# Two graph layers on one core: the first batch's h1 turned by TensorE, small weight loads moved behind the adjacency, and eight slots for the turned attention weights of the last two batches

## The diff under test

In the first batch x is loaded in two halves; h1 stays in float32, is turned by 16 transposes of TensorE into `mix_ps` and `hw_ps`, and is then split by ScalarE and VectorE. The loads of w1, a, bias and beta move from ScalarE's queue to SyncE's, behind the four adjacency loads. For batches 6 and 7 each tile of p has a slot of its own; the four added slots lie in buffers of h1, which are free after the last `project_0`. Most calls in the written order of every engine move, in the loop body too; the excerpt shows those around the start and some of TensorE's.

```diff
+        spare_hi = [part[:, i * NT:(i + 1) * NT] for part in (h1T_hi, h1T_lo) for i in range(2)]
+        spare_lo = [h1_f32[:].bitcast(F16)...[:, i] for i in range(2)]
+        spare_lo += [part[:]... for part in (h1_hi, h1_lo)]
...
+        def slot_of(s, t):
+            return t if s >= B - 2 else t % RING
...
+        def first_bank(k):
+            return (mix_ps, hw_ps)[k][:].rearrange("p b h -> p (b h)")
...
         def _(sp):
-            sp.dma_start(xin[:, 0], x_rows[0]).then_inc(x_loaded[0], 16)
+            sp.dma_start(xin[:, 0, 0:TK], x_rows[0][:, 0:TK]).then_inc(x_first, 16)
+            sp.dma_start(xin[:, 0, TK:NT], x_rows[0][:, TK:NT]).then_inc(x_loaded[0], 16)
             for cut in range(ADJ_CUTS):
                 sp.dma_start(adj_rows[...], adj_tiles[...]).then_inc(adj_loaded[cut], 16)
+            sp.dma_start(w1_raw, ...).then_inc(small_loaded, 16)
+            sp.dma_start(a_rows, ...broadcast_to([P, 2, C])).then_inc(small_loaded, 16)
+            sp.dma_start(bias_rows, ...broadcast_to([P, C])).then_inc(small_loaded, 16)
+            sp.dma_start(beta_col[:], ...).then_inc(small_loaded, 16)
             sp.dma_start(xin[:, 1], x_rows[1]).then_inc(x_loaded[1], 16)
...
             def turn_p_hi(b, s, q, t):
-                r = t % RING
-                wait_first(sp, att_done, NT * b + t + 1 - RING)
+                r = slot_of(s, t)
+                if s == B - 1:
+                    sp.wait_ge(att_done, NT * (B - 2) + t + 1)
+                elif r < RING:
+                    wait_first(sp, att_done, NT * b + t + 1 - RING)
+                else:
+                    sp.wait_ge(g0_done, PAIRS * B)
                 wait_first(sp, p_hi_made, NT * b + t + 1)
-                sp.dma_start_transpose(pT_hi[:, r], p_hi[:, t % 2]).then_inc(pT_hi_landed[r], 16)
+                sp.dma_start_transpose(slot_hi(r), p_hi[:, t % 2]).then_inc(pT_hi_landed[r], 16)
...
-            turn_h1_hi(0, 0, 0, 0)
-            turn_h1_lo(0, 0, 0, 0)
-            turn_h1_lo(0, 0, 0, 1)
-            turn_h1_hi(0, 0, 0, 1)
...
+            def hi_h1T(bb, s, q, k):                                   # ScalarE
+                act.wait_ge(h1_turned, k + 1)
+                act.activation(h1T_hi[:, halves(k)]..., first_bank(k), ACT.Copy).then_inc(h1T_hi_made, 1)
...
+            def lo_h1T(bb, s, q, k):                                   # VectorE
+                dve.wait_ge(h1T_hi_made, k + 1)
+                dve.tensor_tensor(h1T_lo[:, halves(k)]..., first_bank(k), h1T_hi[:, halves(k)]...,
+                                  ALU.subtract).then_inc(h1T_split, 1)
...
+            def turn_h1(bb, s, q, k):                                  # TensorE
+                if k == 0:
+                    pe.wait_ge(consts, 4)
+                for i in range(TK):
+                    pe.wait_ge(h1_made, TK * k + i + 1)
+                    for c in range(CT):
+                        mm = pe.transpose(first_bank(k)[:, (i * CT + c) * P:(i * CT + c + 1) * P],
+                                          h1_rows(s, k)[:, i, c * P:(c + 1) * P], ident[:])
+                mm.then_inc(h1_turned, 1)
...
+            turn_h1(0, 0, 0, 0)
             turn_adj(0, 0, 0, 0)
+            turn_h1(0, 0, 0, 1)
             turn_adj(0, 0, 0, 1)
+            project_0(0, 0, 0, 0)
             turn_adj(0, 0, 0, 2)
             turn_adj(0, 0, 0, 3)
+            project_0(0, 0, 0, 1)
+            project_0(0, 0, 0, 2)
             turn_adj(0, 0, 0, 4)
-            project_0(0, 0, 0, 0)
-            project_0(0, 0, 0, 1)
+            project_0(0, 0, 0, 3)
             turn_adj(0, 0, 0, 5)
-            project_0(0, 0, 0, 2)
-            project_0(0, 0, 0, 3)
             mix(0, 0, 0, 0)
+            turn_adj(0, 0, 0, 6)
             mix(0, 0, 0, 1)
-            turn_adj(0, 0, 0, 6)
             turn_adj(0, 0, 0, 7)
...
             stats_1(0, 0, 0, 0)                                        # VectorE
             stats_1(0, 0, 0, 1)
             degree(0, 0, 0, 0)
+            degree(0, 0, 0, 1)
+            lo_w0(0, 0, 0)
             scale_adj(0, 0, 0, 0)
-            lo_w0(0, 0, 0)
             scale_adj(0, 0, 0, 1)
-            degree(0, 0, 0, 1)
+            scale_adj(0, 0, 0, 2)
             degree(0, 0, 0, 2)
-            scale_adj(0, 0, 0, 2)
             scale_adj(0, 0, 0, 3)
+            lo_h1T(0, 0, 0, 0)
+            degree(0, 0, 0, 3)
             lo_adjT(0, 0, 0, 0)
-            degree(0, 0, 0, 3)
+            lo_h1T(0, 0, 0, 1)
             lo_adjT(0, 0, 0, 1)
```

More of the change, by code:

```diff
@@ L115, in two_layers @@
         adj_scaled = score
+        spare_hi = [part[:, i * NT:(i + 1) * NT] for part in (h1T_hi, h1T_lo) for i in range(2)]
+        spare_lo = [h1_f32[:].bitcast(F16).rearrange("p t c -> p (t c)").rearrange("p (u j i) -> p u j i", u=2, j=NT)[:, i] for i in range(2)]
+        spare_lo += [part[:].rearrange("p t c -> p (t c)").rearrange("p (j i) -> p j i", j=NT) for part in (h1_hi, h1_lo)]
         hw_ps = ctx.enter_context(nc.psum_tensor("hw_ps", [P, 2, HALF], F32))
@@ L147, in two_layers @@
             sem, ("relu_made", "leaky", "masked", "neg_max_made", "exp_made", "beta_ready", "p_made", "p_hi_made", "p_split"))
-        pT_hi_landed = [sem(f"pT_hi_landed_{r}") for r in range(RING)]
-        pT_lo_landed = [sem(f"pT_lo_landed_{r}") for r in range(RING)]
+        pT_hi_landed = [sem(f"pT_hi_landed_{r}") for r in range(2 * RING)]
+        pT_lo_landed = [sem(f"pT_lo_landed_{r}") for r in range(2 * RING)]
         att_done, inv_made = map(sem, ("att_done", "inv_made"))
@@ L173, in of, with slot_hi, slot_lo, landings @@
             return rows[bass.ds(batch, 1)].rearrange("o p t c -> p (o t) c")
-        def landings(b, t):
-            return (b * (NT // RING) + t // RING + 1) * 16
+        def slot_of(s, t):
+            return t if s >= B - 2 else t % RING
+        def slot_hi(r):
+            return pT_hi[:, r] if r < RING else spare_hi[r - RING]
+        def slot_lo(r):
+            return pT_lo[:, r] if r < RING else spare_lo[r - RING]
+        def landings(b, s, t):
+            if s < B - 2:
+                return (b * (NT // RING) + t // RING + 1) * 16
+            return ((B - 2) * (NT // RING) * (t < RING) + b - (B - 2) + 1) * 16
+        def wait_landed(eng, landed, b, s, t):
+            if t < 0:
+                b, s, t = b - 1, s - 1, t + NT
+            if s >= 0:
+                eng.wait_ge(landed[slot_of(s, t)], landings(b, s, t))
         def g0_bank(s, j):
             return hw_ps[:, j - 2] if s == 0 and j >= 2 else mix_ps[:, j % 2]
+        def first_bank(k):
+            return (mix_ps, hw_ps)[k][:].rearrange("p b h -> p (b h)")
         def halves(k):
             return slice(k * TK * CT, (k + 1) * TK * CT)
-        def h1_stage(s, k):
-            return (h2_f32, h2_hi, h2_lo) if s == 0 and k == 1 else (h1_f32, h1_hi, h1_lo)
+        def h1_rows(s, k):
+            return h2_f32 if s == 0 and k == 1 else h1_f32
         def batches(eng, run):
@@ L302, in _ @@
             turn_p_lo(0, 0, 0, 2)
-            turn_h1_hi(2, 2, 0, 0)
-            turn_p_hi(0, 0, 0, 2)
             turn_p_hi(0, 0, 0, 3)
+            turn_p_hi(0, 0, 0, 4)
+            turn_h1_hi(2, 2, 0, 1)
             turn_p_lo(0, 0, 0, 3)
+            turn_p_lo(0, 0, 0, 4)
+            turn_h2_hi(1, 1, 0, 1)
+            turn_h2_lo(1, 1, 0, 1)
+            turn_h1_lo(2, 2, 0, 1)
             batches(sp, run)
[L308 to L313, removed]
             turn_p_hi(5, 5, 0, 5)
             turn_p_lo(5, 5, 0, 5)
+            store(5, 5, 0, 0)
+            turn_p_hi(5, 5, 0, 6)
             turn_p_lo(5, 5, 0, 6)
-            turn_p_hi(5, 5, 0, 6)
+            turn_p_lo(5, 5, 0, 7)
             turn_p_hi(5, 5, 0, 7)
-            store(5, 5, 0, 0)
-            turn_p_lo(5, 5, 0, 7)
             store(5, 5, 0, 1)
@@ L417, in split_1 @@
             def split_1(bb, s, q, k):
[L418 to L424, removed]
+                wait(pool, h1T_lo_landed[1 - k], 16 * (bb - 1 + k))
+                pool.wait_ge(h1_hi_made, NK * (bb - 1) + k + 1)
+                pool.tensor_tensor(h1_lo[:], h1_f32[:], h1_hi[:], ALU.subtract).then_inc(h1_split, 1)
             def split_2(bb, s, q, k):
-                if s == 0 and k == 0:
-                    pool.wait_ge(h1T_lo_landed[1], 16)
                 wait(pool, h2T_lo_landed[1 - k], 16 * (bb + k))
@@ L466, in run @@
                 lo_p(b, s, q, 4)
+                split_1(b + 2, s + 2, q, 1)
                 split_2(b + 1, s + 1, q, 1)
-                split_1(b + 2, s + 2, q, 1)
+                lo_p(b, s, q, 5)
+                add_out(b, s, q, 0)
+                lo_p(b, s, q, 6)
+                add_out(b, s, q, 1)
+                lo_p(b, s, q, 7)
             def inverse_root(b, s, q, cut):
@@ L581, in relu_1 @@
             def relu_1(bb, s, q, k):
-                rows, hi, lo = h1_stage(s, k)
+                rows = h1_rows(s, k)
                 act.wait_ge(norm1, NK * bb + k + 1)
-                if s >= 1:
```

(203 more changed lines are left out.)

445 lines of the change are left out of this document (201 added, 244 removed).

## The program it belongs to

```python
h = relu(layernorm(x))
norm_adj = adj * deg_inv_sqrt[:, None] * deg_inv_sqrt[None, :]      # deg = adj.sum(axis=1)
x = x + (norm_adj @ (h @ w0) + bias)
h = relu(layernorm(x)) @ w1
s1, s2 = h @ a1, h @ a2
e = leaky_relu(s1[:, :, None] + s2[:, None, :], 0.2) * adj
x = x + elu(softmax(e, axis=2) @ h + beta * h)
```

## Baseline

| | |
|---|---|
| time, median of 3 runs | 521.39 us (520.50 to 522.49) |
| profiled execution: time, span | 519.41 us, 517.6 us |
| granted clock of TensorE, mean | 0.973 |
| PE (TensorE matmul) busy | 457.5 us, 88% |
| DVE (VectorE) busy | 402.7 us, 78% |
| ACT (ScalarE) busy | 410.2 us, 79% |
| POOL (GpSimd) busy | 340.8 us, 66% |

### Its profile

One profiled execution on the slowest core, in us unless ns is written; L12 is line 12 of the kernel. 1 busy time (PEld: TensorE's weight loads), 2 busy tenths in 40 slices (PEclk: granted clock), 3 DMA queues, 4 the chain that ended last, 5 costly groups with the idle time before them and its releaser, 6 DMA issues.

```text
span 517.6 us, 11638 instructions
## 1 busy us (share of the span) xinstructions
PE 457.5 (88%) x4032; PEld 402.3 (78%) x4032; DVE 402.7 (78%) x841; ACT 410.2 (79%) x671; POOL 340.8 (66%) x296
## 2 busy tenths in 40 slices
PE   0389969968999999999899999999999999985395
PEld 0278948847888888887788888888888888874284
DVE  3797437988697879887688979887988688787982
ACT  2744647879898988898788999898989868888863
POOL 2733421696869865986389586977698548855585
PEclk9999989989999999999899999999999999999598
DMA  8911290389949995699569994899588764776594
GB/s 279 325 35 21 46 181 1 71 163 192 160 69 182 194 176 105 147 196 179 96 90 177 209 172 62 173 214 161 91 172 131 118 147 93 144 135 126 106 176 124
DMA packets 221897, 72.99 MB, mean 141 GB/s; under 512 B 203664, under 2 KB 220688, under 8 KB 221840
## 3 DMA queue, kind: packets, MB, share of 16 engines
q1 hardware_dynamic: 220864, 71.33, 71.1%
q10 hardware_dynamic: 976, 0.92, 0.6%
HBM read 13.50 MB, written 8.39 MB: 42 GB/s over the span
## 4 chain that ended last, share of the span: by engine, by line
PE 74%; DVE 9%; ACT 6%; POOL 5%; issue 3%; DMA 2%; POOLq 0%; SPq 0%; ACTq 0%; DVEq 0%
PE mix_ps L892 13%; PE mix_ps L894 13%; PE mix_ps L893 13%; PE tr_ps L975 8%; PE tr_ps L979 8%; PE tr_ps L976 8%; PE hw_ps L892 3%; PE hw_ps L894 3%; PE hw_ps L893 3%; DMA adj_rows<-in_adj 2%; DVE score L1198 2%; PE tr_ps L964 2%; POOL score L443 1%; DVE elu_neg L1224 1%; DVE score L1203 1%
## 5 line engine op out<-in xcount | busy, mean ns | idle before, releaser
L443 POOL TENSOR_TENSOR score<-score,p_hi 128x1024 f16<-128x1024 f32 x64 | 143.5, 2243 | 63.5 <-ACT p_hi L659 63.3
L893 PE MATMUL mix_ps<-g_lo,adjT_hi 128*128 128x256 f16 x512 | 139.6, 273 | 0.0
L892 PE MATMUL mix_ps<-g_hi,adjT_hi 128*128 128x256 f16 x512 | 139.6, 273 | 0.0
L894 PE MATMUL mix_ps<-g_hi,adjT_lo 128*128 128x256 f16 x512 | 139.6, 273 | 0.0
L975 PE MATMUL tr_ps<-g_hi,pT_hi 128*128 128x256 f16 x512 | 117.6, 276 | 13.8 <-DVE g_lo L1188 10.8
L976 PE MATMUL tr_ps<-g_lo,pT_hi 128*128 128x256 f16 x512 | 117.5, 276 | 0.0
L1203 DVE CUSTOM_DVE_ANT_0 score<-score,adj_rows 128x1024 f32<-128x1024 f32 x64 | 99.8, 1560 | 1.0 <-DVE score L1198 0.7
L1198 DVE SCALAR_TENSOR_TENSOR score<-tr_ps,s_col,score 128x1024 f32<-128x1024 f32 x64 | 81.1, 1277 | 11.9 <-ACT score L644 11.7
L649 ACT ACTIVATE score<-score,neg_max 128x1024 f32<-128x1024 f32 x64 | 73.2, 1144 | 12.1 <-DVE neg_max L1206 11.0
L659 ACT ACTIVATE p_hi<-score 128x1024 f16<-128x1024 f32 x64 | 66.8, 1051 | 18.3 <-DVE score L1213 18.3
L644 ACT ACTIVATE score<-s_rows,s_col 128x1024 f32<-128x1024 f32 x64 | 71.6, 1140 | 3.6 <-issue 1.5
(11 more groups left out here) (92 smaller groups left out, 886.0 us busy)
## 6 DMA issues: line engine op xcount, KB each, us to landing
xin<-in_x SPq DMA_DIRECT2D x8, 1024.0 KB, 6.0
out_x<-xmid SPq DMA_DIRECT2D x32, 256.0 KB, 2.4
adj_rows<-in_adj SPq DMA_DIRECT2D x4, 1024.0 KB, 14.4
pT_hi<-p_hi SPq DMA_TRANSPOSE x64, 3.3
pT_lo<-score SPq DMA_TRANSPOSE x64, 3.3
pT_hi<-in_L_gnn_weight ACTq DMA_DIRECT2D x1, 256.0 KB, 5.2
pT_hi<-in_L_gnn_W ACTq DMA_DIRECT2D x1, 256.0 KB, 9.1
pT_hi<-in_L_gnn_a ACTq DMA_DIRECT2D x1, 256.0 KB, 11.1
```

The lines of the kernel that those rows point to most:

```text
L443: pool.tensor_tensor(score[:, r, 0:N // 2].bitcast(F16), score[:, r], p_hi[:, t % 2], ALU.subtract).then_inc(p_split, 1)
L892: pe.matmul(dst, left[0], right[0], start=first, stop=False)
L893: pe.matmul(dst, left[0], right[1], start=False, stop=False)
L894: return pe.matmul(dst, left[1], right[0], start=False, stop=last)
```

## Timing with the edit

The edit cost 4.3% of the run time.

The changed kernel takes 542.57 us (median of 4 runs, 540.85 to 546.56) against 520.94 us of the kernel before in the same session: ratio 1.043 (95% interval 1.038 to 1.048), 22 us slower. Its profiled execution has a span of 540.5 us.

A forecast was written before the change was run, and what follows sets the result against it. TensorE was taken to set the pace in the middle, with losses only at the two ends, the last stage bound by softmax and batch 6's leftovers: 521.4 - 5 - 4 = 512.4, predicted 512.5 us, range 506 to 519.5.

The forecast's parts named there:

- the reordered loop should be worth about nothing: Middle, 120 to 400 us: TensorE is busy 277.42 of 280 us, so the new loop order gains about nothing.
- The named way to a slower end: 2.4 us more VectorE work delays adjacency tiles, mix starts no earlier, loop loses one per cent: about 525 us; slower 0.08.
- The start: Before the first mix: h1 products behind two adjacency tiles instead of five, first mix near 35.5 not 40.53 us, minus 5 us.
- The slots: Last stage: eight slots let batch 6's later tiles be turned before its first attend, leaving less over; minus 4 us.
- TensorE's 10.8 us wait for the last g1_lo: At the end: listed among TensorE's losses in a stage bound by the last batch's softmax and batch 6's leftover work.
- The wait for a turned h2: Placed at the end: TensorE waits 5.1 us, part of which the eight slots were to save within minus 4 us.

## Afterwards

### Why the prediction was wrong

The forecast was 512.5 us (range 506 to 519.5) with 0.80 on faster; the changed kernel took 542.57 us, 22 us more than before.

**The main cause** is the new written order of the instructions in the loop, not what the change computes, loads or buffers. With the changed start and the eight slots but the old order the kernel took 512.51 us, so the order costs 30.1 us. The largest piece found is on VectorE: the low parts of g1 (g1 = h @ w1) for tiles 0 and 1, which must leave `hw_ps` before TensorE can go on with `project_1`, come behind the softmax's maximum over tile 6 and, the second of them, its leaky sum of tile 7. That move alone, made in the kernel before, takes it from 520.36 to 544.8 us; undone in the changed kernel it gives back only 10.7 us. TensorE then still waits 1.0 us for the same parts in a middle period, and in the kernel before the move cost granted clock too (0.50 and 0.83 in the 8 us behind one of its waits).

**The step that failed** is "the reordered loop should be worth about nothing", argued from TensorE's 277.42 busy of 280 us. A full TensorE bounds what an order can gain. It says nothing of what one can lose, and that is the distance between each result and the matmul that waits for it. In the kernel before the g1 parts were ready at 344.8 us and the product that needs their bank began at 345.47 us:

```profile
344.00 0.76 DVE L1188 SCALAR_TENSOR_TENSOR g_lo<-hw_ps,g_hi 128x256 f16<-128x256 f32 x2
...
345.47 0.27 PE L892 MATMUL hw_ps<-w_hi,h2T_hi 128*128 128x259 f16 x1
```

That is less than 1 us of slack, on an engine whose neighbouring instruction takes 1.2 to 3 us. The new order used that slack up, and TensorE stood 2.4 us in each middle batch. The move stood in the changed body of VectorE, and the prediction put no price on it.

**The named way to a slower end** was one per cent of the loop and a mix that starts no earlier, 525 us. The loop lost over seven per cent (410.0 against 381.6 us for seven periods), and the mix did start earlier.

**The start** was right in mechanism and too small: minus 5 us by a first mix near 35.5 us. It began at 32.71 us. The start alone brought the kernel to 511.86 us, 8.7 us faster than before, and its 7.6 us at batch 0 (75.94 against 83.50) reach the end nearly whole (span 510.2 against 517.6). The forecast counted VectorE's new order with its old delays and durations. In the new trace the first half of x is there 2.2 us earlier (VectorE waits 5.5 instead of 7.7 us for it), and the split of w0 takes 0.68 us, not the 2.65 us that it took before.

**The slots** were forecast at minus 4 us and are worth nothing under the old order: the changed start took 512.51 us with them and 511.86 without. The forecast took TensorE's 10.8 us wait for the last g1_lo as the sign of an unfinished batch 6. Freed from the slots, it stays at 10.4 us against 9.9 without them: VectorE reaches that g1 part late in its own order, where it is written behind leaky sums and maxima of the last batch. The wait for a turned h2 lies in batch 1, ahead of the loop, where slots of batches 6 and 7 can't help; the forecast put it at the end. That the two parts of the forecast, minus 5 and minus 4 us, gave 512.5 us and the start and slots under the old order took 512.51 is luck: the start brought all of it, the slots nothing.

**The rest of the 30 us.** With the g1 parts early again 19.3 us remain over the old order. The branch between batches 2 and 3 is part of them: written out, the changed kernel is 6.1 us faster. The other part is small losses in every period: with the parts early, TensorE still waits 1.0 us for g1_lo, 0.3 us for an s column and 0.4 us for the sum that frees `mix_ps`, in a middle period that is 2.1 us longer than before. In the changed kernel ScalarE waits 1.8 us for GpSimd's norm, VectorE then stands 2.7 us for ScalarE's relu, and its maxima fall beside GpSimd's splits of h1 and h2 in high and low parts. With those beside the maxima, the splits of the second half of each batch, cut to an eighth of the columns the changed kernel took 529.37 us, in a single run. How these terms divide the rest was not run one by one and stays open.

VectorE's long maxima are tied to GpSimd's splits beside them. In a middle period of the changed kernel the maximum over tile 5 starts 0.1 us after a split of 2.13 us and ends 1.1 us after it, at 3.11 us; the one over tile 6 starts 0.7 us after a split of 2.52 us and ends 1.1 us after it, at 2.87 us. The maximum reads two SBUF tensors and takes 1.22 us alone, while the leaky sum, which takes one input from PSUM, has a mean of 1275 to 1277 ns in the kernel before, in the changed one and with the old order restored. This agrees with a rule of the Trainium skill, on the page "SBUF — State Buffer", section "SBUF: two separate sides": a VectorE instruction with two SBUF inputs and a GpSimd instruction that reads SBUF take a shared pair of ports in turn, and the later one waits for the whole of the other.

### What to carry to other kernels

When an engine is full, read for each of its inputs how long before its use it is ready; a reordering is priced by those slacks, and a busy share can't show them. A small instruction that frees a PSUM bank for TensorE belongs ahead of the long ones whose results are not yet waited for, above all where these can be stretched by another engine. When a change comes with a new order, time the parts under the old order first: here 8 us of gain were hidden under 30 us of loss.

### What the runs showed of the hardware

- With the g1 parts late in the kernel before, a wait of 3.1 us on TensorE cost 6.0 us of period, with a granted clock of 0.50 in the next 4 us and 0.83 in the 4 after; a wait of 3.0 us in the period before it cost 3.8 us, with the granted clock at 1.00. In the changed kernel the waits of 2.4 us around 182, 304 and 361 us had a granted clock of 1.00 behind them, but one did not (0.81 and 0.76 between 416 and 424 us), and its period was 59.4 instead of 57.5 us. The wait of 2.7 us that ended at 120.5 us did not either (0.69 and 0.88 between 120 and 128 us).
- At the loop's branch TensorE, ScalarE and VectorE stood together for about 4 us while GpSimd went on; writing the loop out took 6.1 us off the kernel. "Advanced Engine Details and Errata" of the Trainium skill, "Control Flow Timing", has about 108 ns for a compare and branch. No run here shows the compare and branch by itself: the 4 us are the whole turn as the engines see it.
- GpSimd's additions are stretched by VectorE as well: in the changed kernel the one at 341.24 us takes 2.25 us, as it starts while a maximum of VectorE runs and ends 1.1 us after it, and the one at 367.66 us, with no maximum beside it, 1.27 us.
